# Five DMA issue sites moved from the SyncE queue to the ScalarE queue in a transformer layer of five stages

## The chip, the cores and the metric

One Trainium2 chip, eight cores. Each core runs the same program on its own batch element; nothing is exchanged between them. The time of a run is the device time of its slowest core, in microseconds. A core has TensorE (PE), VectorE (DVE), ScalarE (ACT), GpSimd (POOL) and SyncE (SP); each takes its instructions in program order, and they meet only through semaphores. A transfer is issued by an instruction in one engine's stream and counts up a semaphore when its data has landed.

## The reference, cut to what matters

```python
# x: (8, 4096, 1024) f32, one batch element per core
x = x + 0.5 * ffn(layernorm(x))        # ffn: 3 cycles of a 1024-1024-512-256-1 net that
                                       # gives a coupling, then out += coupling * twist(out)
x = x + attn(layernorm(x))
x = x + 0.5 * ffn(layernorm(x))

def attn(h):                           # causal linear attention, chunk by chunk
    q, k, v = h @ w_q.T, h @ w_k.T, h @ w_v.T
    sq, sk = elu(q) + 1, elu(k) + 1
    A = (sq_i @ sk_i.T) * mask         # inside a chunk
    num = A @ v_i + sq_i @ S           # S += sk_i.T @ v_i after each chunk
    den = A.sum(-1) + sq_i @ z         # z += sk_i.sum()
    local = num / clip(den)
    mem = (sq @ memory) / clip(sq @ memory_norm)
    return (g * mem + (1 - g) * local) @ w_o.T
```

## The kernel before

Each core holds 4096 tokens as 8 blocks (`NBLK`) of 512 (`T`), with the 1024 features as 8 tiles (`DT`) of 128 partitions. Five stages follow each other, each in a `DBlk` that all engines leave together: P0, p1, P2, P3, p4. p1 and p4 are the two feed-forward passes, P3 makes the mean for the second one; the change touches none of these three.

`DBlk` only records what each engine is told to do and writes it out per engine, in the order in which the Python code emitted it. So the order within one engine's stream is the order of the `@blk.<engine>` functions in the source, whatever loop they stand in. `wait_ge` is an instruction of the stream too: all that stands behind it on that engine waits with it. `Slot` remembers the semaphore value at which a buffer is free, and `slot.wait(q)` emits that wait. For ScalarE, VectorE and GpSimd, `_Guard` puts a `drain` ahead of an instruction whose operands the same engine has just written or read (class `_Guard`; nearly all instructions carry line L97 or L206 in the profile, the helpers' own lines, so tiles tell them apart).

**P0** (from line 601) prepares weights and transposes the input. `emit_weight_load` brings the 14 strips of `gw1`, `gw2`, `gw3` through two f32 buffers (SP loads, VectorE casts). Then five 1024x1024 matrices are made bf16 in DRAM (`awq`, `awk`, `awv`, `awm`, `awo`), 40 strips of 512 KB: load into `wstage_a` (issued on SP, L667), cast on ScalarE into `wcast_bf`, store (issued on SP, L686). Behind them in SP's stream stand the block loop's load `x0t<-hs` and its store `x0f<-stg`, eight of each; in ScalarE's stream the block's `Square` into `xq0_bf`, on which VectorE's `sqc` sum waits. VectorE makes a cast and a `sumc` sum of the block before that.

**P2** (from line 1363) is the attention. Blocks go in pairs: `emit_lnq(b)`, `emit_lnq(b+1)`, `emit_tra` and `emit_zupd` of both, then `emit_pb`, `emit_sup`, `emit_wo` of b, then the same three of b+1.

- `emit_lnq`: SP loads `x_sb`; layer norm on all engines gives `xn_p2`; then for q and for k eight strips `it` of 128 output features. For a strip, a 256 KB transfer brings the weights into one of two slots of `wq_strip` or `wk_strip` (issued on SP, L1578, once the matmuls of strip it-2 have freed the slot), TensorE waits for it and for the PSUM slot and runs 8 matmuls into `pA_`, ScalarE makes `t_rb`, `a_sb`, `t_eb` from that, GpSimd adds them into `sq_bf` or `sk_bf`. ScalarE's strip waits for the strip's matmuls and for GpSimd's addition of the strip before (`t_eb` has one buffer). After the 16 strips come 64 matmuls for v, whose weights are resident.
- `emit_tra`: transposes, A, denominators; ends with four small ScalarE operations on `row1`, `row2` and a broadcast by TensorE.
- `emit_pb`: eight strips `et` of `memory`, into the same two slots as `wq_strip` (SP, L1838), and from block 1 on a ScalarE cast `S_bfs<-S_f` per strip; 20 or 12 matmuls per strip.
- `emit_wo`: eight strips of `wo_strip` (SP, L1977), 8 matmuls each, VectorE adds into `x_sb`; then SP stores `x2f<-x_sb` once the last addition is done. That store stands in SP's stream ahead of the first `memory` strip of the next `emit_pb`.

The source order around the strip's transfer in `emit_lnq`, the same before and after:

```python
for it in range(DT):
    @blk.sync     # the queue that the change replaces
    ...           # slot wait, dma_start of strip it
    @blk.tensor
    ...           # wait for the strip and the PSUM slot, 8 matmuls of strip it
    @blk.scalar
    ...           # wait for these matmuls; t_rb, a_sb, t_eb of strip it
    @blk.gpsimd
    ...           # sq_bf or sk_bf of strip it
```

Of the kernel before, what the change touches and what calls it, by code (L numbers as in the profile page):

```python
# [104 lines left out]
def build_program(dump=None):  # L105
# [111 lines left out]
    def GS(blk):  # L217
        return blk.scalar
# [11 lines left out]
    with st:  # L230
# [370 lines left out]
        with ExitStack() as p0s, nc.named_scope("P0"):  # L601
# [50 lines left out]
            with DBlk() as blk:  # L652
# [5 lines left out]
                for wsrc, wdst in [(wqT, awq), (wkT, awk), (wvT, awv),  # L658
                                   (memw, awm), (woT, awo)]:
                    for kt in range(DT):  # L660
                        slot = nstrip % 2
                        nstrip += 1
                        sw = s_wlda2[slot]
                        sst = s_wst2[slot]
                        free_at = wslot_free.get((id(wstage_a), slot))

                        @blk.sync  # L667
                        def _(q, kt=kt, slot=slot, free_at=free_at, wsrc=wsrc, sw=sw):
                            if free_at is not None:
                                q.wait_ge(s_wcast_a.h, free_at)  # L670
                            q.dma_start(out=wstage_a[:, slot, :],
                                        in_=wsrc[kt * 128:(kt + 1) * 128, :])\
                                .then_inc(sw.h, 16)
                        sw.v += 16

                        @GS(blk)
                        def _(s, kt=kt, slot=slot, sw=sw, ld=sw.v, sst=sst, st=sst.v):
                            s.wait_ge(sw.h, ld)
                            if st >= 16:
                                s.wait_ge(sst.h, st)  # L680
                            s.copy(out=wcast_bf[:, slot, :], in_=wstage_a[:, slot, :])\
                                .then_inc(s_wcast_a.h, 1)
                        s_wcast_a.v += 1
                        wslot_free[(id(wstage_a), slot)] = s_wcast_a.v

                        @blk.sync  # L686
                        def _(q, kt=kt, slot=slot, wc=s_wcast_a.v, wdst=wdst, sst=sst):
                            q.wait_ge(s_wcast_a.h, wc)
                            q.dma_start(out=wdst[kt * 128:(kt + 1) * 128, :],
                                        in_=wcast_bf[:, slot, :]).then_inc(sst.h, 16)  # L690
                        sst.v += 16
# [671 lines left out]
        with ExitStack() as ps, nc.named_scope("P2"):  # L1363
# [68 lines left out]
            with DBlk() as blk:  # L1432
# [10 lines left out]
                def emit_lnq(b):  # L1443
# [3 lines left out]
                    @blk.sync  # L1447
                    def _(q, b=b, slot=slot, s_ld=s_ld):
                        xslot[slot].wait(q)
                        xslot_sc[slot].wait(q)  # L1450
                        q.dma_start(
                            out=x_sb[:, slot, :, :],
                            in_=x1f[:, :, b * T:(b + 1) * T].rearrange("dt p t -> p dt t"),
                        ).then_inc(s_ld.h, 16)
# [115 lines left out]
                    for which, wst, wsem2, wslot2, dram_w, dst in (  # L1570
                            ("q", wq_strip, s_wq2, wq_slot, awq, sq_bf),
                            ("k", wk_strip, s_wk2, wk_slot, awk, sk_bf)):
                        for it in range(DT):
                            psl = it % 2
                            wsl = it % 2
                            wsem = wsem2[wsl]

                            @blk.sync  # L1578
                            def _(q, b=b, it=it, wsl=wsl, wsem=wsem, wst=wst,
                                  dram_w=dram_w, wslot2=wslot2):  # L1580
                                wslot2[wsl].wait(q)
                                q.dma_start(
                                    out=wst[:, wsl, :, :],
                                    in_=dram_w[:, it * 128:(it + 1) * 128]
                                    .rearrange("(dt p) f -> p dt f", p=128))\
                                    .then_inc(wsem.h, 16)
                            wsem.v += 16
                            w_ld = wsem.v

                            @blk.tensor  # L1590
                            def _(te, b=b, it=it, psl=psl, wsl=wsl, xn=xn_done,
                                  wsem=wsem, wl=w_ld, wst=wst, which=which):
                                if it == 0 and which == "q":
                                    te.wait_ge(s_ve.h, xn)
                                te.wait_ge(wsem.h, wl)
                                pAs[psl].wait(te)
                                for dt in range(DT):
                                    i = te.matmul(
                                        out=pA_[:, psl, :],
                                        lhsT=wst[:, wsl, dt, :],  # L1600
                                        rhs=xn_p2[:, b % 2, dt, :],
                                        start=(dt == 0), stop=(dt == DT - 1))
                                i.then_inc(s_te.h, 1)
                            s_te.v += 1
                            mm_done = s_te.v
                            wslot2[wsl].set(s_te)

                            @blk.scalar
                            def _(s, it=it, psl=psl, mm=mm_done, po_prev=s_po.v):
                                s.wait_ge(s_te.h, mm)  # L1610
                                trb_slot[it % 2].wait(s)
                                if po_prev:
                                    s.wait_ge(s_po.h, po_prev)
                                s.activation(out=t_rb[:, it % 2, :], in_=pA_[:, psl, :],
                                             func=AF.Relu)
                                s.activation(out=a_sb[:, :], in_=pA_[:, psl, :],
                                             func=AF.Relu, scale=-1.0)
                                s.activation(out=t_eb[:, :], in_=a_sb[:, :],
                                             func=AF.Exp, scale=-1.0).then_inc(s_sc.h, 1)
                            s_sc.v += 1  # L1620
                            elu_done = s_sc.v
                            pAs[psl].set(s_sc)

                            @blk.gpsimd
                            def _(g, b=b, it=it, el=elu_done, dst=dst, which=which):
                                g.wait_ge(s_sc.h, el)
                                if it == 0:
                                    (sqbf if which == "q" else skbf)[b % 2].wait(g)
                                g.tensor_tensor(out=dst[:, b % 2, it, :],
                                                in0=t_rb[:, it % 2, :],  # L1630
                                                in1=t_eb[:, :], op=ALU.add)\
                                    .then_inc(s_po.h, 1)
                            s_po.v += 1
                            trb_slot[it % 2].set(s_po)
                        if which == "q":
                            st2[(b, "sq")] = s_po.v
                        else:
                            st2[(b, "sk")] = s_po.v
# [189 lines left out]
                def emit_pb(b):  # L1828
# [3 lines left out]
                    for et in range(DT):  # L1832
# [2 lines left out]
                        msl = et % 2  # L1835
                        msem = s_wm2[msl]

                        @blk.sync  # L1838
                        def _(q, et=et, msl=msl, msem=msem):
                            wm_slot[msl].wait(q)  # L1840
                            q.dma_start(
                                out=mem_strip[:, msl, :, :],
                                in_=awm[:, et * 128:(et + 1) * 128]
                                .rearrange("(dt p) f -> p dt f", p=128))\
                                .then_inc(msem.h, 16)
# [123 lines left out]
                def emit_wo(b):  # L1969
                    slot = b % 2  # L1970
                    O_done = st2[(b, "O")]
                    for ft in range(DT):
# [1 line left out]
                        wsl = ft % 2  # L1974
                        swo = s_wo2[wsl]

                        @blk.sync  # L1977
                        def _(q, b=b, ft=ft, wsl=wsl, swo=swo):
                            wo_slot[wsl].wait(q)
                            q.dma_start(  # L1980
                                out=wo_strip[:, wsl, :, :],
                                in_=awo[:, ft * 128:(ft + 1) * 128]
                                .rearrange("(et p) f -> p et f", p=128))\
                                .then_inc(swo.h, 16)
# [310 lines left out]
```

## Time and profile before

| | us |
|---|---|
| median of 2 runs | 5508.16 (5482.45 and 5533.86) |
| the profiled execution's own time | 5498.2 |
| its span (core 1, the slowest) | 5496.6 |
| spans of all cores | 5408.8 to 5496.6 |
| busy in the span: PE, DVE, ACT, POOL | 2747.1, 1710.0, 1260.0, 222.3 |
| P0, p1, P2, P3, p4 (from the times at which the stages' first transfers are issued) | about 550, 1419, 1651, 350, 1527 |

The profile is one execution. Busy time counts instructions of the datapaths; waits and the issue of transfers are not in it. A line of the timeline gives start, length, engine, operation, tiles and, in brackets, how long the engine sat idle before it and what released it. PEclk is the granted TensorE clock as a share of 2.4 GHz, so 0.50 is 1.2 GHz.

### The profile page before, as it was taken

To read this page: it belongs to the slowest core of one execution; us is meant where nothing else is said; L and a number is where in the kernel's file an instruction comes from. 1 tells how busy PE (TensorE), PEld (TensorE's weight loads), DVE (VectorE), ACT (ScalarE), POOL (GpSimd) and SP (SyncE) were. 2 spreads that over 40 slices of the span, in tenths; PEclk is the share of its full clock that TensorE was granted. 3 is DMA by queue.
4 is the path that set the end of the run, shared out by engine and by line. 5 is a ranking of instruction groups with operands and counts; after the bars stand their busy time and mean duration, and the time that the engine had idled before them with its cause. 6 is when DMAs were issued, how large, how long until landed. Compare 5 with 4: busy or idle time off the path is not lost. (4 is left out here: it accounts for less than half of the span.)

```text
span 5496.6 us, 35069 instructions; the slowest of 8 cores (5408.8 to 5496.6 us)
## 1 busy us (share of the span) xinstructions
PE 2747.1 (50%) x10855; PEld 1137.4 (21%) x10855; DVE 1710.0 (31%) x2383; ACT 1260.0 (23%) x1457; POOL 222.3 (4%) x203
## 2 busy tenths in 40 slices
PE   0022255564555636756856756733146355454564
PEld 0011021221222212312312312310012122222222
DVE  0055323324233222322322322335331422323323
ACT  1111132232232323022123122111132122232231
POOL 0000000000000001111111111100000000000000
PEclk9965577776777878888888888865577667676676
DMA  3432200001000022231222231232200100100000
GB/s 117 146 122 107 96 0 31 31 0 61 0 31 16 14 74 54 62 83 40 61 75 49 60 81 44 56 97 77 96 0 0 42 19 2 60 0 31 16 0 31
DMA packets 356484, 272.82 MB, mean 50 GB/s; under 512 B 271285, under 2 KB 273361, under 8 KB 356306
## 3 DMA queue, kind: packets, MB, share of 16 engines
q1 hardware_dynamic: 356306, 270.59, 16.3%
q8 instruction: 94, 1.54, 0.1%
q14 instruction: 84, 0.69, 0.0%
HBM read 192.96 MB, written 77.59 MB: 49 GB/s over the span
## 5 line engine op out<-in xcount | busy, mean ns | idle before, releaser
L206 PE MATMUL p1pH<-p1xnp,p1cw 128*128 128x512 bf16 x1536 | 386.8, 418 | 267.8 <-DVE p1outf L97 265.9
L206 PE MATMUL p4pH<-p4xnp,p4cw 128*128 128x512 bf16 x1536 | 413.8, 440 | 213.8 <-DVE p4outf L97 210.5
L206 PE MATMUL ptr<-idf,x0t 128*128 128x128 f32 x256 | 58.7, 402 | 455.6 <-DMA x0t<-hs 357.1
L206 PEld LDWEIGHTS p1pH<-p1xnp,p1cw 128*128 128x128 bf16 x1536 | 160.4, 106 | 499.3 <-issue 353.7
L206 PEld LDWEIGHTS p4pH<-p4xnp,p4cw 128*128 128x128 bf16 x1536 | 166.2, 110 | 466.3 <-issue 383.0
L97 DVE TENSOR_SCALAR p4crow<-row,c 1x512 bf16<-1x512 f32 x24 | 12.8, 533 | 797.5 <-ACT row L97 797.5
L97 DVE TENSOR_SCALAR p1crow<-row,c 1x512 bf16<-1x512 f32 x24 | 12.8, 533 | 743.8 <-ACT row L97 743.8
L206 PE MATMUL p4pG<-p4h,p4cw 128*128 128x512 bf16 (+1 forms) x816 | 202.0, 406 | 57.5 <-ACT p4h L97 57.5
L206 PE MATMUL pA_<-xn_p,wq_strip 128*128 128x512 bf16 x512 | 135.3, 415 | 169.8 <-DVE xn_p L97 108.0
L97 ACT ACTIVATE p4h<-p4pH,b1c 128x512 bf16<-128x512 f32 x192 | 132.3, 689 | 380.0 <-PE p4pH L206 378.9
L206 PE MATMUL p1pG<-p1h,p1cw 128*128 128x512 bf16 (+1 forms) x816 | 183.8, 379 | 58.0 <-ACT p1h L97 58.0
L97 ACT ACTIVATE p1h<-p1pH,b1c 128x512 bf16<-128x512 f32 x192 | 132.3, 689 | 333.4 <-PE p1pH L206 332.4
L97 DVE CAST v_bf<-pB_ 128x512 bf16<-128x512 f32 x64 | 44.3, 692 | 491.5 <-PE pB_ L206 491.5
L97 POOL TENSOR_TENSOR sq_bf<-t_rb,t_eb 128x512 bf16<-128x512 bf16 x64 | 73.6, 1151 | 2580.3 <-ACT t_eb L97 2446.1
L97 ACT CAST p4xnp<-p4outf 128x4096 bf16<-128x4096 f32 x24 | 86.4, 3601 | 387.0 <-DVE p4outf L97 387.0
L97 ACT ACTIVATE row<-row 1x512 f32<-1x512 f32 x80 | 50.3, 628 | 530.9 <-DVE row L97 528.6
L206 PE MATMUL pA_<-xn_p,wk_strip 128*128 128x512 bf16 x512 | 120.7, 378 | 97.9 <-ACT t_eb L97 97.9
L97 ACT ACT_TABLE_LOAD x37 | 47.5, 1283 | 478.5 <-DMA x_sb<-x2f 127.2
L97 ACT ACTIVATE t_rb<-pA_ 128x512 bf16<-128x512 f32 x128 | 76.5, 598 | 349.9 <-PE pA_ L206 175.2
L206 PE MATMUL p1pR<-xb_bf,ones_col_bf 128*1 128x512 bf16 x64 | 28.6, 628 | 250.5 <-ACT xsq_bf L97 250.5
L97 ACT CAST p1xnp<-p1outf 128x4096 bf16<-128x4096 f32 x24 | 86.4, 3601 | 292.9 <-DVE p1outf L97 292.9
L206 PE MATMUL pD_<-xn_bf,wo_strip 128*128 128x512 bf16 x512 | 129.0, 404 | 48.7 <-DMA wo_strip<-awo 40.5
(218 smaller groups left out, 4431.8 us busy)
## 6 DMA issues: line engine op xcount, KB each, us to landing
x_sb<-x2f SPq DMA_DIRECT2D x12, 2048.0 KB, 9.1
x0t<-hs SPq DMA_DIRECT2D x8, 2048.0 KB, 12.8
x0f<-stg SPq DMA_DIRECT2D x8, 2048.0 KB, 7.8
x_sb<-x1f SPq DMA_DIRECT2D x8, 2048.0 KB, 11.2
wq_strip<-awq SPq DMA_DIRECT2D x64, 256.0 KB, 3.3
wk_strip<-awk SPq DMA_DIRECT2D x64, 256.0 KB, 3.2
wq_strip<-awm SPq DMA_DIRECT2D x64, 256.0 KB, 3.1
wo_strip<-awo SPq DMA_DIRECT2D x64, 256.0 KB, 3.3
```

The lines of the kernel that those rows point to most:

```text
L97: res = fn(*args, **kw)
L206: i = getattr(e, name)(*a, **kw)
```

## The change

Five functions that issue transfers go from `blk.sync` to `blk.scalar`, at the same place in the source: the load and the store of P0's 40 weight strips, and in P2 the strips of q and k, of `memory` and of `w_o`. That is 40 + 40 issues in P0 and 128 + 64 + 64 in P2. Their waits go with them. No transfer, buffer, semaphore or matmul changes. SP keeps `gw`, `x0t`, `x0f`, `wv_sb`, `x_sb` and `x2f`.

```diff
@@ -664,7 +664,7 @@   P0, load of a weight strip
-                        @blk.sync
+                        @blk.scalar
                         def _(q, kt=kt, slot=slot, free_at=free_at, wsrc=wsrc, sw=sw):
                             if free_at is not None:
                                 q.wait_ge(s_wcast_a.h, free_at)
@@ -683,7 +683,7 @@   P0, store of a weight strip
-                        @blk.sync
+                        @blk.scalar
                         def _(q, kt=kt, slot=slot, wc=s_wcast_a.v, wdst=wdst, sst=sst):
                             q.wait_ge(s_wcast_a.h, wc)
                             q.dma_start(out=wdst[kt * 128:(kt + 1) * 128, :],
@@ -1575,7 +1575,7 @@   P2, emit_lnq, strips of q and k
-                            @blk.sync
+                            @blk.scalar
                             def _(q, b=b, it=it, wsl=wsl, wsem=wsem, wst=wst,
                                   dram_w=dram_w, wslot2=wslot2):
                                 wslot2[wsl].wait(q)
@@ -1835,7 +1835,7 @@   P2, emit_pb, strips of memory
-                        @blk.sync
+                        @blk.scalar
                         def _(q, et=et, msl=msl, msem=msem):
                             wm_slot[msl].wait(q)
                             q.dma_start(
@@ -1974,7 +1974,7 @@   P2, emit_wo, strips of w_o
-                        @blk.sync
+                        @blk.scalar
                         def _(q, b=b, ft=ft, wsl=wsl, swo=swo):
                             wo_slot[wsl].wait(q)
                             q.dma_start(
```

## Rows read from the trace of the kernel before

**Rows 1.** Attention stage: length; busy PE, PEld, DVE, ACT, POOL; clock; DMA share; GB/s.
```profile
1969.00:3620.00 1651.00, 1069.53 (x4568) 441.39 (x4568) 479.08 (x672) 351.96 (x497) 220.93 (x192) 0.85 0.25 63
```

**Rows 2.** Waits of PE in the attention stage: total, times, longest, us.
```profile
PE pA_ L206 <- ACT t_eb L97: 141.8, 97, 2.0
...
PE pA_ L206 <- DMA wq_strip<-awm: 44.6, 6, 10.6
```

**Rows 3.** Timeline of SP alone, block 1's third q strip being issued.
```profile
2120.58 0.36 SPq L206 DMA_DIRECT2D wq_strip<-awq  x1
```

**Rows 4.** Timeline, strips of block 1 up to the v matmuls.
```profile
2116.93 5.77 PE L206 MATMUL pA_<-xn_p,wq_strip 128*128 128x512 bf16 x16 [13.42 <-DVE xn_p L97]
...
2120.71 0.60 ACT L97 ACTIVATE t_rb<-pA_ 128x512 bf16<-128x512 f32 x1 [21.92 <-PE pA_ L206]
2121.21 0.59 ACT L97 ACTIVATE a_sb<-pA_ 128x512 f32<-128x512 f32 x1
...
2123.82 1.89 PE L206 MATMUL pA_<-xn_p,wq_strip 128*128 128x512 bf16 x8 [1.11 <-DMA wq_strip<-awq]
2123.88 0.60 ACT L97 ACTIVATE t_rb<-pA_ 128x512 bf16<-128x512 f32 x1 [1.38 <-POOL sq_bf L97]
...
2125.22 0.63 ACT L97 ACTIVATE t_eb<-a_sb 128x512 bf16<-128x512 f32 x1
...
2168.61 13.98 PE L206 MATMUL pB_<-wv_sb,xn_p 128*128 128x512 bf16 x64
```

**Rows 5.** Granted clock by stretch, block 0's first q strip and its later strips.
```profile
2018.00:2022.00 4.00, 3.78 (x9) 1.31 (x10) 0.00 (x0) 0.11 (x1) 0.00 (x0) 0.50 0.00 0
...
2030.00:2070.00 40.00, 22.23 (x96) 8.41 (x95) 0.00 (x0) 20.55 (x34) 13.78 (x12) 1.00 0.42 107
```

**Rows 6.** The broadcast matmuls behind gaps of 4.6 to 5.2 us: durations ns; clock.
```profile
L206 PE MATMUL pD_<-row,ones_row_f x64: 1052/1056/1188, 2000.8 to 3458.9; 1*128 1x512 f32 x64
...
PE pD_ L206 <- ACT row L97: 36.6, 8, 4.6
...
1999.00:2005.00 6.00, 3.75 (x4) 1.16 (x4) 1.00 (x2) 0.78 (x2) 0.00 (x0) 0.50 0.00 0
```

**Rows 7.** Strip transfers: KB each, median us to landing; and minimum, median, maximum.
```profile
wq_strip<-awq SPq DMA_DIRECT2D x64, 256.0 KB, 3.3
...
DMA to landing us min/median/max: 2.8/3.1/14.9
```

**Rows 8.** Timeline, end of block 0's emit_wo and start of block 1's emit_pb.
```profile
2285.87 0.36 SPq L206 DMA_DIRECT2D wo_strip<-awo  x1
...
2289.05 1.89 PE L206 MATMUL pD_<-xn_bf,wo_strip 128*128 128x512 bf16 x8 [0.74 <-DMA wo_strip<-awo]
2291.09 0.69 DVE L97 TENSOR_TENSOR x_sb<-x_sb,pD_ 128x512 f32<-128x512 f32 x1 [1.94 <-PE pD_ L206]
2291.85 0.36 SPq L206 DMA_DIRECT2D x2f<-x_sb  x1
2292.30 4.34 SPq L206 DMA_DIRECT2D wq_strip<-awm  x2
...
2301.58 3.57 PE L206 MATMUL pA_<-sq_bf,S_bfs 128*128 128x512 bf16 x8 [10.63 <-DMA wq_strip<-awm]
```

**Rows 9.** Timeline of the first stage: gw strips, the 40 weight strips, block 0.
```profile
16.27 20.76 SPq L206 DMA_DIRECT2D wstage<-gw  x14
...
37.08 0.42 SPq L206 DMA_DIRECT2D wstage0a<-wqT  x1
...
265.12 1.05 ACT L97 CAST wcast_bf<-wstage0a 128x1024 bf16<-128x1024 f32 x1 [4.65 <-DMA wstage0a<-woT]
...
275.28 3.62 ACT L97 ACTIVATE xq_bf<-x0t 128x4096 bf16<-128x4096 f32 x1 [9.11 <-DMA x0t<-hs]
...
281.83 4.41 DVE L97 TENSOR_REDUCE sqc<-xq_bf 128x4 f32<-128x4096 bf16 x1
```

## The prediction

> **What bounds the kernel now.** I read the stage table first, then the waits inside the attention stage, then its timeline, because four of the five moved sites are there. The stage lasts 1651 us and TensorE is busy for 1070 us of it, ScalarE for 352 us and GpSimd for 221 us [rows 1]. No engine is full, so order and waits set the time. What the reader should see in the waits of TensorE: the largest item, 141.8 us in 97 waits, ends with ScalarE's `t_eb`, which gives back a PSUM slot in the q and k strips; transfers end only small waits, except the first `memory` strip of a block, with 10.6 us at the longest [rows 2]. The strips of q and k run two deep today. SP issues strip it+2 as soon as the matmuls of strip it are done, while TensorE works on strip it+1 and ScalarE is one strip behind. The 15 steps and the last strip's matmuls together take 2168.61 - 2116.93 = 51.7 us in block 1 [rows 4], about 3.4 us a strip: the loop of ScalarE's three operations and GpSimd's addition. The transfer, about 3.1 us from issue to landing [rows 7], is nearly hidden in it.
>
> **The change part by part: q and k strips.** No instruction is added. What moves is where the issue stands. On SP only other issues stood ahead of it. In ScalarE's stream the issue of strip it+1 stands behind `t_rb`, `a_sb` and `t_eb` of strip it, and the first of these waits for the matmuls of strip it. So the transfer of strip it+1 can't start before the matmuls of strip it have ended and ScalarE has come through them, and the matmuls of strip it+1 wait for that transfer. Two slots remain, but only one is ever being filled. The new loop closes over four pieces:
>
> - matmuls start to `t_rb` start. With the clock at 1.2 GHz it is 2120.71 - 2116.93 = 3.78 us [rows 4]; at 2.4 GHz the same 8 matmuls took 2291.09 - 2289.05 = 2.04 us to VectorE's answer [rows 8].
> - `t_rb` start to `t_eb` start: 2125.22 - 2123.88 = 1.34 us [rows 4]. The guard puts a drain ahead of `t_eb`, so ScalarE's instruction stream doesn't come past this point sooner.
> - `t_eb` start to issue. No transfer is issued on ScalarE in this trace, so I bound it. The floor is 0: `a_sb` started 0.50 us after `t_rb`, which lasted 0.60 us [rows 4], so the stream hands on an instruction and does not stop until it has ended. The ceiling is the whole of `t_eb`, 0.63 us, plus a hop of about 0.1 us. I take 0.1 us, nearer to the row that shows the overlap.
> - issue to matmuls: 2123.82 - 2120.58 = 3.24 us in the one place where the strip was late [rows 3, 4]; the landings have minimum 2.8 and medians of 3.1 and 3.3 us [rows 7]. An issue by ScalarE isn't in the trace; SP's took 0.36 us, which is inside the landing [rows 3]. I take 3.1 us, with 2.8 and 3.3 as ends.
>
> The Trainium skill (Perfetto Trace Analysis, "DVE / Act Engine Instruction") has the sequencer free for its next instruction once it has pushed one into the wait queue. By that rule the third piece is near 0.1 us, and by the other reading, an issue behind a finished `t_eb`, it is 0.7 us; the difference over 120 steps is 76 us, which the fourth rival below carries from rows alone.
>
> Which clock? Today it is at 0.50 for the first strip of a block and at 1.00 for the others, with TensorE idle for at most 2.0 us ahead of a strip [rows 2, 5]. In the new loop TensorE would idle about 0.1 + 1.34 + 0.1 + 3.1 = 4.6 us after each strip. The nearest rows are the broadcast matmuls behind idle times of 4.6 us and more: all 64 took 1052 ns or longer, and the clock over one such place is 0.50 [rows 6]. So the clock has fallen by the time such a gap ends. The first strip ran all of its 8 matmuls at 0.50 [rows 5], so one strip's work does not bring it back in time. I take 1.2 GHz for all strips.
>
> A step is then 3.78 + 1.34 + 0.1 + 3.1 = 8.3 us. A block has 16 strips. The first one is issued ahead of the 13 us of layer norm and is hidden, so 15 steps count, 15 x 8.32 = 124.8 us, plus 3.4 us for the matmuls of the last strip until v starts: 128.2 us against 51.7 us. That is +76.5 us a block, **+612 us** for eight. GpSimd's addition, 220.93 / 192 = 1.15 us [rows 1], is over long before the next `t_rb`. The slot wait that moves along finds its slot free already, so nothing behind it on ScalarE is held up. The v matmuls need no strip but stand behind k's in TensorE's stream, so they cover nothing.
>
> **Memory and w_o strips.** Here ScalarE's stream holds nothing that waits for the current strip. The cast `S_bfs` of a strip waits for the same freeing as the transfer of the strip, two strips back. The transfer still starts then, and the cast follows at most 0.4 us later. Cost 0 within the runs of strips; the cover is a strip's 16 to 20 matmuls, about 4 us at 1.89 us for 8 [rows 4], against 3.1 us of transfer. For an even block the first memory strip will stand behind `emit_tra`'s four operations on `row1` and `row2`; the cover is TensorE's broadcast, 3.75 us [rows 6].  If the cover were gone, 3.1 us would be paid per block. In `emit_wo` ScalarE has no other work and does what SP did; behind its last slot wait stand only the next block's casts: 0.
>
> There is a gain at the turn from `emit_wo(b)` to `emit_pb(b+1)`. SP could not issue the first memory strip until the last addition was done and the `x2f` store, 2 MB, was issued in front of it: issued at 2292.30, matmuls at 2301.58, TensorE idle for 10.6 us [rows 8]. On ScalarE that strip stands right behind the last `w_o` issue, which went out at 2285.87 [rows 8], so it lands at about 2289.6, before the last `w_o` matmuls end. Four such turns, 42 us [rows 2]. The clock would not fall there either: 8 matmuls in 3.57 us instead of 1.89 us, about 1.7 us a turn or 7 us. Then the store meets the third memory strip in the transfers; I take back 5 us. Together **-44 us**, ends -25 and -50.
>
> **P0.** The 40 strips are serial today (load, cast, store, next load) and stay so on ScalarE: from 37.08 to 266.17 they take 5.7 us each [rows 9]. But they no longer stand behind the 14 gw strips: 37.08 - 16.27 = 20.8 us earlier. And `x0t` of block 0 no longer stands behind them on SP, so its transfer, VectorE's cast and the `sumc` sum are done by then. Today `sqc` starts 281.83 - 266.17 = 15.7 us after the last cast; then only `Square`, 3.6 us, is left, which gives 12.0 us. Of 32.8 us I give 5 back to transfers that now run side by side: **-28 us**, ends -10 and -33. The unknown cost of an issue on ScalarE would appear here 80 times; at 0.1 us each that is 8 us and inside the ends. The block loop after that is unchanged.
>
> **The sum.** +612 - 44 - 28 = +540 us. Made against the profiled execution, 5498.2 us: 6038 us. The median of the two runs is 5508 us, so 9.6% above it; about 2% is what a measurement of this kernel can tell from no change.
>
> **The rivals.**
>
> 1. *The clock stays up or comes back within a strip.* A step is 2.04 + 1.34 + 0.1 + 3.1 = 6.58 us, 15 of them and 1.9 us are 100.6 us, +48.9 us a block, +391 us in all, and 5817 us. For it: between strips today the clock stays at 1.00 although TensorE works little more than half the time [rows 5]. Against it: rows 6. A mixture lies between 5817 and 6038. Chance 17%, of which 7 points lie above 5930.
> 2. *Only the seat of the issue changes* (not slower). If ScalarE's stream could take the issue ahead of the wait in `t_rb`, or a transfer were short enough, every strip would still land under the loop of 3.4 us. What is left are the gains, 5498 - 72 = 5426 us, within 2%. The Trainium skill (DMA: Bandwidth & Descriptors, "Issuing engines are not separate DMA queues") says that transfers issued by different engines run on the same 16 DMA engines and that spreading them saves only the time to initiate them; by that rule alone the change would be near nothing. For it: the issue takes only 0.36 us [rows 3]. Against it: one engine keeps its order, and the shortest landing of 2.8 us [rows 7] comes after the matmuls. It decides from the point at which a step costs less than 72 / 120 = 0.6 us more than today, and the cheapest step I can build from rows, 2.04 + 1.34 + 0 + 2.8 = 6.2 us, costs 2.8 us more. Chance 3%.
> 3. *The turns and P0 give nothing back*, because store and strips collide: 612 us alone, 6110 us. In my range; it has no chance of its own and is part of the forecast's spread.
> 4. *The issue waits until `t_eb` has ended.* 0.63 us x 120 = +76 us, 6114 us. For it: no row has such an issue. Against it: the overlap of rows 4. Chance 15%. Together with landings of 3.3 us (0.2 x 120 = 24 us) or a slower issue it goes over 6130 us; 5 of the 15 points lie there.
>
> **How the numbers follow.** The forecast (1.2 GHz, issue at dispatch) has 65%; its own spread is 36 us down and 24 us up for landings of 2.8 and 3.3 us, and some 20 to 40 us for the two gains, so about 5985 to 6090. The range 5930 to 6130 leaves out 3 + 10 + 5 = 18%. Faster by over 2%: 1%, for a gain nothing in the profile shows; within 2%: 3%, rival 2 less that; slower by over 2%: 96%.
>
> **What would show each step right or wrong.** In the timeline of the changed kernel: TensorE's wait at `pA_` should be ended by the transfers of `wq_strip` and `wk_strip`, 120 times with 4.5 to 5 us each, where today it is ended by `t_eb`, and the stretch from a block's first q matmul to its v matmuls a clock of 0.50; the issue should stand at the start of `t_eb` and not after its end. That stretch should take 128 us. The wait of 10.6 us at the four turns should be gone, and block 0's `sqc` should start near 254 us. It would be wrong if the issue were taken early (steps of 3.4 us), if the clock held (steps of 6.6 us), or if an issue on ScalarE cost much more than 0.36 us, which P0's steps of 5.7 us would show alone.

## The result, and the profile after

The changed kernel takes 6005 us (median of 11 runs), against 5498 us of the kernel before (median of 10 runs beside it). The ratio is 1.103, with a 95% interval from 1.098 to 1.108. Some executions of every version here, before and after alike, run a few per cent longer with a lower clock on the cores of one die; the two medians include them, the ratio leaves them out, and so do the comparisons below.

The first view is that of the cores, here cores 1 and 5 of the kernel before (core 1 ended last):

```profile
core 1: 5496.6 us, clock 0.757
...
core 5: 5435.4 us, clock 0.773
```

and cores 3 and 5 of the changed kernel (core 3 ended last):

```profile
core 3: 6001.6 us, clock 0.732
...
core 5: 5992.9 us, clock 0.731
```

Slowest against slowest the difference is 505 us; on core 5 it is 557.5 us. Before any reading of the change, this difference of 52 us has to be explained. Nearly all of it lies in the last stage, which the change doesn't touch: cores 1 and 5 of the kernel before issue the stage's first `p4xsb` load at 3952.7 and 3943.5 us, 9 us apart, and end 61 us apart. (The stage's own first transfer, `p4wst`, is issued at 3931.8 us on core 1, so p4 takes about 1565 us and P3 about 312, not the 1527 and 350 of the table above.) One of the groups of TensorE's instructions in that stage, on core 1 and then on core 5 (instructions, busy us, mean ns of one, idle time before them):

```profile
L206 PE MATMUL p4pG<-p4h,p4cw 128*128 128x512 bf16 (+1 forms) x816 | 202.0, 406 | 57.5 <-ACT p4h L97 57.5
```

```profile
L206 PE MATMUL p4pG<-p4h,p4cw 128*128 128x512 bf16 (+1 forms) x816 | 183.8, 379 | 57.4 <-ACT p4h L97 57.4
```

On core 1 the same matmuls took 406 ns instead of 379; the changed kernel has 379 ns here on its slowest core too. The clean size of the change is therefore that of core 5, +557 us, and the ratio agrees with it: 6005 / 1.103 = 5444 us, which is 561 us less.

The attention stage of the changed kernel, core 3 (length; busy PE, PEld, DVE, ACT, POOL; clock; DMA share; GB/s), which answers to [rows 1]:

```profile
1953.00:4177.00 2224.00, 1248.17 (x4568) 472.14 (x4568) 478.97 (x672) 351.30 (x497) 220.66 (x192) 0.73 0.18 47
```

The stage grew from 1651 to 2224 us. ScalarE and GpSimd are as busy as before in microseconds (351 and 221). TensorE is busy for 179 us more with the same 4568 matmuls, because its clock in the stage went from 0.85 to 0.73. The rest is waiting. The waits of TensorE in it (total, times, longest), which answer to [rows 2]:

```profile
PE pA_ L206 <- DMA wk_strip<-awk: 310.4, 64, 5.6
PE pA_ L206 <- DMA wq_strip<-awq: 272.0, 56, 5.6
...
PE pD_ L206 <- DMA wo_strip<-awo: 46.0, 36, 3.1
...
PE pA_ L206 <- DMA wq_strip<-awm: 7.5, 6, 2.8
```

There are 64 + 56 = 120 waits for q and k strips, (310.4 + 272.0) / 120 = 4.85 us each. The wait for `t_eb`, 141.8 us before, is gone from the list, and the waits for memory strips fell from 44.6 to 7.5 us.

The timeline of block 0's second and third q strip shows one step:

```profile
2007.64 0.63 ACT L97 ACTIVATE t_eb<-a_sb 128x512 bf16<-128x512 f32 x1
2007.66 0.37 ACTq L206 DMA_DIRECT2D wq_strip<-awq  x1
...
2010.97 3.57 PE L206 MATMUL pA_<-xn_p,wq_strip 128*128 128x512 bf16 x8 [4.58 <-DMA wq_strip<-awq]
...
2014.70 0.60 ACT L97 ACTIVATE t_rb<-pA_ 128x512 bf16<-128x512 f32 x1 [6.43 <-PE pA_ L206]
...
2016.03 0.63 ACT L97 ACTIVATE t_eb<-a_sb 128x512 bf16<-128x512 f32 x1
2016.10 0.37 ACTq L206 DMA_DIRECT2D wq_strip<-awq  x1
...
2019.13 3.57 PE L206 MATMUL pA_<-xn_p,wq_strip 128*128 128x512 bf16 x8 [4.59 <-DMA wq_strip<-awq]
```

From one strip's matmuls to the next: 3.73 us to `t_rb`, 1.33 to `t_eb`, 0.07 to the issue, 3.03 to the matmuls, 8.16 us together. The mean over the 120 such steps of this core is 8.39 us: 3.75, 1.33, 0.07 and 3.24. In [rows 4] the same stretch was about 3.4 us. The issue stands 0.02 to 0.07 us behind the start of `t_eb`, while that is still running.

### The profile page after: what moved, and what is told of

It reads as the page before. It is cut to its first block and busy times, and to the rows that moved or that the text cites. A ratio compares the mean times of both kernels' runs of the same rounds, so it can differ in the third digit from the quotient of the medians.

```text
span 6001.6 us, 35069 instructions; the slowest of 8 cores (5957.1 to 6001.6 us)
## 1 busy us (share of the span) xinstructions
PE 2868.3 (48%) x10855; PEld 1154.1 (19%) x10855; DVE 1709.9 (28%) x2383; ACT 1257.5 (21%) x1457; POOL 222.1 (4%) x203
## 5 line engine op out<-in xcount | busy, mean ns | idle before, releaser
L206 PE MATMUL p1pH<-p1xnp,p1cw 128*128 128x512 bf16 x1536 | 386.8, 418 | 267.9 <-DVE p1outf L97 265.9
L206 PE MATMUL p4pH<-p4xnp,p4cw 128*128 128x512 bf16 x1536 | 389.0, 420 | 213.8 <-DVE p4outf L97 210.5
L206 PE MATMUL pA_<-xn_p,wq_strip 128*128 128x512 bf16 x512 | 226.5, 621 | 380.0 <-DMA wq_strip<-awq 272.0
L206 PE MATMUL pA_<-xn_p,wk_strip 128*128 128x512 bf16 x512 | 226.1, 620 | 310.4 <-DMA wk_strip<-awk 310.4
L206 PE MATMUL ptr<-idf,x0t 128*128 128x128 f32 x256 | 55.5, 383 | 443.9 <-DVE stg L97 296.0
L206 PEld LDWEIGHTS p1pH<-p1xnp,p1cw 128*128 128x128 bf16 x1536 | 160.3, 106 | 499.3 <-issue 353.9
L206 PEld LDWEIGHTS p4pH<-p4xnp,p4cw 128*128 128x128 bf16 x1536 | 160.6, 106 | 447.3 <-issue 303.1
L206 PE MATMUL p1pG<-p1h,p1cw 128*128 128x512 bf16 (+1 forms) x816 | 183.8, 379 | 57.8 <-ACT p1h L97 57.8
L206 PE MATMUL p4pG<-p4h,p4cw 128*128 128x512 bf16 (+1 forms) x816 | 183.8, 379 | 57.3 <-ACT p4h L97 57.3
L206 PEld LDWEIGHTS pA_<-xn_p,wq_strip 128*128 128x128 bf16 x512 | 65.3, 136 | 547.0 <-issue 547.0
L206 PEld LDWEIGHTS pA_<-xn_p,wk_strip 128*128 128x128 bf16 x512 | 65.3, 136 | 471.2 <-issue 471.2
L206 PE MATMUL p1pR<-xb_bf,ones_col_bf 128*1 128x512 bf16 x64 | 28.6, 627 | 251.2 <-ACT xsq_bf L97 251.2
```

The source lines that it names most:

```text
L206: i = getattr(e, name)(*a, **kw)
```

## The experiments

Each edit is against the kernel before or the changed kernel, as said; all of them compute the whole. Where spans are compared, they are those of core 5, of which the kernel before has 5435.4 us and the changed kernel 5992.9 us. "P2" below is the time from the issue of the `wv_sb` load to the issue of the last `x2f` store, on core 5: 3602.4 - 1967.8 = 1634.6 us before, 4155.8 - 1944.5 = 2211.3 us in the changed kernel. Between executions of one kernel with the same clock on core 5 its span differs by up to 15 us (5423.5 to 5438.1 in one series of the kernel before), and each span and P2 below is from one profiled execution; so a difference of a few us between two spans says nothing. P2 is steadier: in the version that moves only P0's sites it came out at 1634.8 us, against 1634.6 before.

### Only the q and k strips, and all but them

From the kernel before, one site moved (L1578), and then the four others (L667, L686, L1838, L1977):

```
-                            @blk.sync
+                            @blk.scalar
                             def _(q, b=b, it=it, wsl=wsl, wsem=wsem, wst=wst,
```

> Only the issues of the q and k strips go to ScalarE; P0, memory and w_o strips stay on SP. Theory (order): all of the loss is in these 128 issues, because the transfer of a strip stands behind the elementwise work of the strip before. In the changed kernel's trace the stretch from a block's first q matmul to its v matmuls is 129 us against 52 us, eight times, so +619 us over the kernel before, and the turns (10.6 us each) and P0 stay as they were: about 6060 to 6120 us, ratio 1.11 to 1.125. Rival (many small costs): if the loss came partly from ScalarE having 336 issues in all, this kernel would be clearly faster than the changed one, below 5950 us.

> The complement: P0, memory and w_o strips on ScalarE, q and k strips on SP. Theory (order): no transfer stands behind work that waits for it, and the two gains remain, about 42 us at the turns and 18 to 23 us in P0: 55 to 65 us below the kernel before, ratio 0.985 to 0.992, slower clock phases aside. Rival (an issue costs more on ScalarE): 208 issues at even 0.3 us of lost ScalarE time would eat the gain, ratio 1.00 or above.

The q and k strips alone gave a ratio of 1.122 (1.111 to 1.132) and a span of 6052.7 us: +617. The other four sites alone gave 0.989 (0.987 to 0.991) and a span of 5371.2 us: -64. The sum, +553, is within 5 us of the whole change, so the parts hardly disturb each other. The forecast for q and k alone had a time of 6060 to 6120 us, and two executions took 6056 and 6058, just below; the rival's 5950 is out. With all but q and k moved, the kernel is a little faster than the one it started from, by 1.1%. Its waits of TensorE in the attention stage:

```profile
PE pA_ L206 <- ACT t_eb L97: 138.7, 95, 2.0
...
PE pD_ L206 <- DMA wo_strip<-awo: 45.2, 32, 3.2
```

The old bound of the q and k strips is back, and the wait for memory strips has left the top of the list.

### Is it the engine, or the place in its order?

The first of two tests leaves all issues on ScalarE, but issues strip n+2 ahead of `t_rb` of strip n, right after the wait for its matmuls, and strips 0 and 1 of a block up front. From the changed kernel (cut):

```
                             def _(s, it=it, psl=psl, mm=mm_done, po_prev=s_po.v, n=n):
                                 s.wait_ge(s_te.h, mm)
+                                if n + 2 < 2 * DT:
+                                    issue_strip(s, n + 2)
                                 trb_slot[it % 2].wait(s)
```

> All five sites on ScalarE as in the changed kernel, but the issue of q or k strip n+2 stands in ScalarE's stream ahead of t_rb of strip n instead of behind t_eb of strip n+1 (strips 0 and 1 of a block up front). Same engine, same transfers, same buffers, two strips deep again. Theory (order): the loop is back at 3.4 us a strip and the time that of e2_all_but_qk within 10 us, ratio 0.985 to 0.995. Rival (the engine: an issue by ScalarE is itself expensive, or its queue is slower): most of the 500 us stays, ratio above 1.05.

The span was 5368.9 us, 2 us from that of the version with q and k on SP. More executions with the same clock on core 5 read 5372.1, 5375.0 and 5380.0 us, against 5370.6 and 5374.4 of that version. P2 took 1591.2 us, against 1591.4 there. The timeline (core 5) of two steps:

```profile
2003.36 0.37 ACTq L206 DMA_DIRECT2D wq_strip<-awq  x1
...
2003.83 1.89 PE L206 MATMUL pA_<-xn_p,wq_strip 128*128 128x512 bf16 x8 [0.62 <-ACT t_eb L97]
...
2006.60 0.37 ACTq L206 DMA_DIRECT2D wq_strip<-awq  x1
...
2007.24 1.89 PE L206 MATMUL pA_<-xn_p,wq_strip 128*128 128x512 bf16 x8 [1.52 <-ACT t_eb L97]
```

The same engine, the same 128 issues of 0.37 us, the step 3.4 us, and TensorE waits for `t_eb` as it did before. The issues of ScalarE cost nothing that can be seen in P2.

The second test is the opposite: every issue stays on SP, but SP gets ScalarE's order. From the kernel before:

```
                                 wslot2[wsl].wait(q)
+                                if prev_elu is not None:
+                                    q.wait_ge(s_sc.h, prev_elu)
```

> Kernel before, with every issue still on SP, but each q/k strip's issue (but a block's first) also waits until ScalarE has finished t_eb of the strip before, which is where the issue stands in ScalarE's order in the changed kernel. Nothing is left out. Theory (the order costs, not the engine): the step is that of the changed kernel, 8.3 us, plus the rest of t_eb that ScalarE's own issue doesn't wait for (0.63 us) and a hop to SP: about 8.9 to 9.0 us a strip, TensorE waits 120 times for the strips about 5.2 us at a granted clock of 0.50, and the spans on the undisturbed die grow by (8.95 - 3.4) x 120, some 665 to 700 us, to about 6110 to 6140. Rival (ScalarE's queue is itself slow, or issuing takes its time from the activations): on SP the wait is harmless or costs only its own 1 to 2 us a strip, spans below 5700.

The ratio was 1.131 (1.127 to 1.135), the span of core 5 6129.5 us and that of the slowest core 6138.7, both inside what the theory of order gave (6110 to 6140) and far from the rival's 5700. Its waits of TensorE (core 5):

```profile
PE pA_ L206 <- DMA wk_strip<-awk: 357.5, 64, 7.0
PE pA_ L206 <- DMA wq_strip<-awq: 306.6, 56, 6.3
```

That is 5.5 us a wait, 0.7 us more than on ScalarE: SP waits for the end of `t_eb` and issues 0.71 us after its start, where ScalarE's own issue stood 0.07 us behind it (means of 120). So the loss comes with the order on either engine, and with a good order it is absent on either.

### Is the clock in the step?

From the changed kernel, 12 matmuls of 128x512 that nobody reads, behind each q or k strip but a block's last, into a PSUM bank that is free there:

```
                                 i.then_inc(s_te.h, 1)
+                                if not (which == "k" and it == DT - 1):
+                                    te.wait_ge(s_wld.h, w_ready)
+                                    pBs[0].wait(te)
+                                    for r in range(NFILL):
+                                        te.matmul(out=pB_[:, 0, :], ...)
```

> The changed kernel with 12 more matmuls (128x512, bf16, results thrown away) behind the 8 of each q or k strip but the last, so TensorE works through about 2.6 of the 4.6 us in which it waits for the next strip. Output unchanged. Theory (clock): the granted clock stays at or near 1.00 in the strips, the 8 matmuls take 1.9 instead of 3.6 us and a step 6.6 instead of 8.3 us: up to 200 us faster than the changed kernel, about 5800 to 5880 us. Rival (the clock is a bystander, the step is set by the transfer and ScalarE alone): 12 more matmuls a strip change nothing or cost, 6000 us or more.

TensorE got 1440 matmuls more to do, and the span of core 5 fell from 5992.9 to 5794.0 us. The timeline of core 3 and, behind it, the view by stretches (columns as above):

```profile
2008.95 1.89 PE L207 MATMUL pA_<-xn_p,wq_strip 128*128 128x512 bf16 x8 [2.37 <-DMA wq_strip<-awq]
...
2010.68 2.75 PE L207 MATMUL pB_<-xn_p,wv_sb 128*128 128x512 bf16 x12
...
2015.65 1.89 PE L207 MATMUL pA_<-xn_p,wq_strip 128*128 128x512 bf16 x8 [2.22 <-DMA wq_strip<-awq]
```

```profile
2002.00:2062.00 60.00, 40.29 (x180) 16.93 (x180) 0.00 (x0) 16.41 (x27) 10.33 (x9) 1.00 0.18 40
```

The step is 6.70 us here (L207 is L206 of the others, one line further down), the strip's matmuls take 1.89 us, and the granted clock is 1.00, that is 2.4 GHz. It doesn't hold everywhere: 112 of the 128 strips ran in 1.89 us, and the mean step is 6.92 us. In the changed kernel the clock over one strip's matmuls and over the gap behind them reads 0.50 each, 1.2 GHz:

```profile
2010.90:2014.60 3.70, 3.57 (x8) 1.02 (x8) 0.00 (x0) 0.00 (x0) 0.00 (x0) 0.50 0.00 0
2014.60:2019.10 4.50, 0.00 (x0) 0.00 (x0) 0.00 (x0) 1.82 (x3) 1.15 (x1) 0.50 0.26 58
```

Of the four pieces of the step (means of 120 on core 5), only the first changed, from 3.75 to 2.29 us; the other three are 1.33, 0.07 and 3.23 us, as without the filling. So where the clock is low it costs about 1.7 us of the 8.4, and filling the gaps brought back 189 us in the eight stretches from q to v, 199 us in the whole span. The rest of the loss stays as it is, whatever the clock.

### The landing as a term of the step

From the changed kernel, the weights for q, k, memory and w_o are kept strip by strip in DRAM, so that a strip's load reads 2 KB a partition in one piece, and the stores of P0 write pieces of 256 B instead:

```
-        awq = nc.dram_tensor("awq", [D, D], BF16, kind="Internal").ap()
+        awq = nc.dram_tensor("awq", [DT, 128, DT, 128], BF16, kind="Internal").ap()
...
-                                    in_=dram_w[:, it * 128:(it + 1) * 128]
-                                    .rearrange("(dt p) f -> p dt f", p=128))\
+                                    in_=dram_w[it])\
```

> Changed kernel, with the four cast weights q, k, memory and w_o kept strip by strip in DRAM, so that each strip's load reads one run of 2 KB a partition instead of 8 of 256 B; the 32 stores of P0 that write them scatter 256 B runs instead. Nothing is left out. Theory (the strip's landing is a term of the 8.3 us step, one for one): the landing falls from 3.0 to at most 2.7 us, the span by 120 x (3.0 - landing) or more, 36 to 60 us, to 5940 to 5965, and TensorE's waits for strips fall by the same. Rival A (landing is fixed cost, not packets): landing and span unchanged within 5 us. Rival B (stores of small runs in P0 cost more than this gains): last cast of the weights later than 259 us, span not below 6001.

The median landing fell from 3.0 to 2.6 us:

```profile
wq_strip<-awq ACTq DMA_DIRECT2D x64, 256.0 KB, 2.6
wk_strip<-awk ACTq DMA_DIRECT2D x64, 256.0 KB, 2.6
```

Core 5's span fell by 55.5 us to 5937.4, P2 by 72.9 us to 2138.4. The stretch from q to v took 122.7 us a block on average against 129.3, which is 53 us over eight blocks, or 0.44 us a step, and the mean landing of the q and k strips went down by 0.43 us (3.00 to 2.57): in this order the landing goes into the time one for one. The ratio to the kernel before, 1.103 (1.101 to 1.106), doesn't show the gain, as the slowest cores of two of its three executions ran at a lower clock; three of the four executions have core 5 at 5936.4 to 5940.9 us. Rival B was half right. The weight casts of P0 ended 20 us later (the last started at 274.0 instead of 253.6 us on core 5), and P2 began 19.3 us later; it only didn't outweigh the gain.

### The gains one by one

Two runs take the P0 sites and the memory site from the kernel before, one at a time (the edit is `@blk.sync` to `@blk.scalar` at L667 and L686, or at L1838).

> Kernel before with only the load and store of P0's weight strips on ScalarE. Nothing is left out. Theory: the first x0 load starts 33 us earlier, about half of it given back to the collision of the side-by-side loads: block 0's first sqc (its end of P0) 15 to 20 us earlier, and the whole the same -15 to -23 us, since what follows is a chain. Rival (later waits of P1 take the gain up): below 5 us in the whole.

> Kernel before with only the memory strips of emit_pb issued by ScalarE. Nothing is left out. Theory: the 10.6 us wait of TensorE for the first two memory strips at the change of block goes in 7 turns (gain 5 to 7 us each, since the w_o strips and the x_sb load move closer): -35 to -45 us, spans of the undisturbed die near 5395. Rival (the gain of the turns is a whole-kernel effect of w_o's issue): here within 10 us of the kernel before.

P0 alone: the first `sqc` on core 5 at 262.3 us instead of 281.7, P2 begins 14.6 us earlier, and the span is 5421.1 us, -14 us. The first is as forecast. For the end the one profiled execution is a poor witness: four more with core 5 at the same clock read 5411.9 to 5417.7 us, and the kernel before beside them had a median of 5438 there, so the gain lies between 14 and 26 us, where -15 to -23 was forecast. The memory site alone missed what I expected of it: ratio 0.998 (0.996 to 1.000), span 5415.9 us, -20 instead of -35 to -45, and P2 went down by 24.2 us, where all four sites together took 43.2 us off it (1591.4 us). Where the rest went is in the timeline of the turn, core 5, memory strips on ScalarE and w_o strips still on SP:

```profile
2289.70 0.36 SPq L206 DMA_DIRECT2D x2f<-x_sb  x1
...
2290.15 4.61 SPq L206 DMA_DIRECT2D wo_strip<-awo  x2
...
2292.87 0.37 ACTq L206 DMA_DIRECT2D wq_strip<-awm  x1
...
2300.88 2.42 PE L206 MATMUL pA_<-sq_bf,S_bfs 128*128 128x512 bf16 x8 [4.10 <-DMA wq_strip<-awm]
```

With the memory strips off its queue, SP is free to issue the first two w_o strips of the next block straight behind the store. They and the 2 MB of the store are under way when the third memory strip is asked for, and TensorE waits 4.10 us for that one; it took 7.6 us to land, the longest of its kind in this run. With the w_o site moved as well, the same place reads:

```profile
2270.37 0.36 SPq L206 DMA_DIRECT2D x2f<-x_sb  x1
...
2273.54 0.37 ACTq L206 DMA_DIRECT2D wq_strip<-awm  x1
...
2279.42 1.89 PE L206 MATMUL pA_<-sq_bf,S_bfs 128*128 128x512 bf16 x8 [1.96 <-ACT S_bfs L97]
```

The w_o strips now stand behind ScalarE's casts and come later. The third memory strip still took 5.4 us beside the store, but it was there by the end of the cast, which now ends the wait, of 1.96 us. All four such turns look alike: TensorE's wait there was 10.6 us before, 4.1 with the memory site moved and 1.96 with w_o moved as well. In TensorE's waits of P2, 8 of the 19 us lie with the memory strips (20.2 us with the memory site alone; 4.3, and 7.8 for the casts, with all four sites), some 7 with the w_o and q strips, the rest in its busy time. That the w_o pair, and not the store alone, delays the strip is argued from these two timelines; no run held back just that pair.

### Two steps further

The best version so far (all sites but q and k moved) still waits 45 us for w_o strips, and at each load of a block's activations, whose 2 MB take 12.5 us to land (median of `x0t` in P0, core 5). The first run lends the w_o strips 2, 3, 6 and 7 the two buffers of `wk_strip`, idle at that time (first cut). The second one (second cut) also asks for a block's activations one block earlier in P0, and in P2 right behind the `x2f` store of the block that had the buffer.

```
+                        lent = ft % 4 >= 2
+                        swo = (s_wk2 if lent else s_wo2)[wsl]
+                        wo_buf = wk_strip if lent else wo_strip
```

```
+                    if b == 0:
+                        emit_x0_load(0)
+                    if b + 1 < NBLK:
+                        emit_x0_load(b + 1)
```

> The version with P0, memory and w_o strips on ScalarE and q/k strips on SP (5372.9 us of span), and w_o strips 2, 3, 6, 7 of a block loaded into the two buffers of wk_strip, which are idle then: four w_o strips ahead instead of two. Nothing is left out. Theory: TensorE's waits for w_o strips (43 us, 38 times, at most 3.2) are there because a w_o strip's 1.8 us of matmuls don't cover its landing of 3.6 with two buffers, and with four they do: 45 -> below 10 us, span -35 to -43 us, to about 5333. Rival: four loads side by side land slower and collide with the x2f store and x_sb load of the turns, so the waits come back there: within 10 us of 5373.

> As the run before (four w_o strips ahead), and besides each block's activations are asked for one block earlier: in P0 block b+1's x0t ahead of block b's store, in P2 block b+2's x_sb right behind block b's x2f store. Nothing is left out. Theory: each P0 block waits 12.7 us for the landing of its x0t, seven of them go (up to -90 us), and three of P2's block pairs wait some 13 us for x_sb (-40): span -100 to -130 us against the run before, to about 5205 to 5235. Rival: P0's blocks are held by the store's buffer or by ScalarE's and VectorE's own work, so that the load is hidden anyway: -10 to -50 us.

With four w_o strips under way, their wait went from 45.2 us in 32 to

```profile
PE pD_ L206 <- DMA wo_strip<-awo: 0.6, 1, 0.6
```

and the span to 5324.6 us on core 5 (-47; -35 to -43 was forecast). With the loads ahead, the span of core 5 is 5184.8 us, the whole 5191.7 us in the median of 6 runs, and the ratio to the kernel before 0.957 (0.953 to 0.960). P2 then starts at 1856.8 instead of 1945.3 us (-88.5, forecast up to -90) and lasts 1490.3 instead of 1543.7 us (-53, forecast -40). The -140 us of the span against the run before lie beyond the forecast of -100 to -130. This version beats both kernels.

## Why the prediction was right, point by point

- **The q and k strips, +612 us.** Right in mechanism and size. The stretch from a block's first q matmul to its v matmuls was 128.2 us in the forecast; on core 5 the eight blocks took 128.8 to 129.8 us, where they had taken 51.4 to 52.2, and the sum over the eight is +621 us. The four pieces, 3.78, 1.34, 0.1 and 3.1 us, came out as 3.75, 1.33, 0.07 and 3.25 in the mean of that core's 120 steps, so the piece from issue to matmuls is the one that was set too low, by 0.15 us; the landings of these strips range from 2.8 to 3.8 us. The 120 waits are there with 4.85 us each (4.5 to 5 was said), and the experiment on ScalarE with strips issued ahead shows that the order alone carries them.
- **The clock.** Most strips ran their 8 matmuls in 3.57 us, at 1.2 GHz, as said. It was not all of them: 109 of 128 did on core 3, the others took 3.20 to 3.54 us, and the clock over block 0's stretch (2003 to 2131 us) reads 0.59 and not the 0.50 that was said. The prediction's "at most 2.0 us" of idle time ahead of a strip today overlooks one of 2.3 us that a q strip's transfer ended. The run with filled gaps gives the term alone, 6.92 us a step on average and 6.70 in the one shown, against the 6.58 of the first rival. That rival had nearly the right price and the wrong condition.
- **The issue behind `t_eb`.** ScalarE's issue was taken at the start of `t_eb`, 0.02 to 0.07 us behind it, so the fourth rival (+76 us) is out; SP in ScalarE's order, which has to wait for the end, shows what it would have cost: 139.2 us from q to v on average, 9.9 us a block or 79 us in all over the changed kernel. The rule of the Trainium skill that was set beside this term (Perfetto Trace Analysis, "DVE / Act Engine Instruction") agrees with the trace: the issue begins while `t_eb`, 0.63 us long, is still running.
- **Only the seat of the issue changes.** Out as a forecast for this change (-72 us forecast, +557 measured), but right about the issuing engine as such: with strips issued ahead, ScalarE's issues and SP's differ by 0.2 us in P2. For those strips the Trainium skill's rule (DMA: Bandwidth & Descriptors, "Issuing engines are not separate DMA queues") fits the runs. Its other half, that a second issuing engine saves only the time to initiate a transfer, doesn't: the four other sites gave 64 us by no longer standing behind what else SP had to wait for and issue. That an issue takes a place in the order of the engine's other work is what decided, both ways. (The chances for "not slower" add up to 4%, where the only rival for it has 3%; a slip of one point.)
- **Memory and w_o strips, -44 us.** On core 5 P2 grew by 576.7 us, of which 621 are the q and k strips, so the rest gave 44 us; with q and k left out it gave 43.2 us, too. The sum of the part was right, its split was not: it put all of it down to the memory strips and the w_o site at zero. The memory site alone gave 24 us, and the other 19 came only with the w_o site moved as well; that it gives them by holding its first strips back from the turn is argued from the timelines above, not shown. The turn in the changed kernel (core 3), which answers to [rows 8], has no gap before the first memory strip; at the third one TensorE waits 1.97 us:

```profile
2424.16 0.55 ACTq L206 DMA_DIRECT2D wq_strip<-awm  x1
...
2427.09 1.89 PE L206 MATMUL pD_<-xn_bf,wo_strip 128*128 128x512 bf16 x8 [0.22 <-DMA wo_strip<-awo]
...
2428.81 1.89 PE L206 MATMUL pA_<-sq_bf,S_bfs 128*128 128x512 bf16 x8
...
2429.89 0.36 SPq L206 DMA_DIRECT2D x2f<-x_sb  x1
```

- **P0, -28 us.** Too much, and in relative terms the term that was sized worst. Core by core, the first `sqc` started 15.7 to 26.3 us earlier than before, 21.3 in the mean, 22.8 on core 5. On core 3, whose rows follow, it was to start near 254 us and started at 264.12, 17.7 us earlier than in [rows 9], which are of core 1. Its two halves there: the tail behind the last cast gave 11.4 us (12.0 was said), but the head start of 20.8 us shrank to 265.12 - 258.86 = 6.3 us at the last cast. So the transfers side by side took back 14.5 us on this core (and 9.4 on core 5, whose last cast came 11.4 us earlier), where I had given 5. The rows of the changed kernel that answer to [rows 9] show who pays:

```profile
16.26 30.94 SPq L206 DMA_DIRECT2D wstage<-gw  x14
16.27 0.40 ACTq L206 DMA_DIRECT2D wstage0a<-wqT  x1
...
47.25 0.42 SPq L206 DMA_DIRECT2D x0t<-hs  x1
47.53 0.40 ACTq L206 DMA_DIRECT2D wstage0a<-wqT  x1
...
58.57 1.04 ACT L97 CAST wcast_bf<-wstage0a 128x1024 bf16<-128x1024 f32 x1 [11.54 <-DMA wstage0a<-wqT]
...
258.86 1.04 ACT L97 CAST wcast_bf<-wstage0a 128x1024 bf16<-128x1024 f32 x1 [4.44 <-DMA wstage0a<-woT]
...
264.12 4.42 DVE L97 TENSOR_REDUCE sqc<-xq_bf 128x4 f32<-128x4096 bf16 x1 [196.65 <-ACT xq_bf L97]
```

  The gw loads took 30.9 us instead of 20.8, and the fifth weight strip, asked for 0.3 us behind the 2 MB of `x0t`, kept ScalarE waiting for 11.5 us, some 7 us more than a strip alone (4.6 us, the median before); another 6 us went in the three strips before it, beside the gw loads, with waits of 6.0 to 7.2 us. The forecast had seen a small collision and not that the strip chain is serial, so that each lateness in it stays. Undisturbed, a strip's step on ScalarE is still 258.86 - 253.37 = 5.5 us: the issue costs no more there.
- **The sum.** +540 us was forecast against the profiled execution of 5498.2 us, so 6038; the median is 6005. On core 5 the stages give -23 us up to the start of P2, +577 in P2 (+621 for q and k, -44 for the rest) and +4 behind it, 557.5 us together, so the sum was 17.5 us low: 9 from the q and k strips, 5 from P0, 4 from stages for which nothing was forecast. The forecast time was still 33 us high, because the execution it was added to had lost 52 us in its last stage to a lower clock on cores 0 to 3, while core 5 of the same execution stood at 5435 us. The two errors are of opposite sign and the second one is the larger; that the time came as close as 33 us is partly luck, the sum of +540 is not.

## What to carry to other kernels

Ask of a moved transfer what it now stands behind, not which engine issues it: a load that fills the next buffer must be issued ahead of the wait for the current one, or two buffers work as one. When a site leaves a queue, look at what that queue can now issue earlier, and what that will collide with; a serial chain keeps every collision. Add a forecast to the cores that nothing disturbed, by the view of the cores, and not to the slowest one alone.

## What the runs showed of the hardware that I had not expected

More work on TensorE made the kernel shorter: 1440 discarded matmuls took 199 us off the span of core 5, because with them between the strips 112 of 128 strips ran at 2.4 GHz. And on core 3 ScalarE waited 11.5 us instead of 4.6 for one 512 KB weight strip of P0 that was asked for 0.3 us behind a 2 MB load on another queue; on the other cores the same strip's wait was 4.6 to 11.3 us. So a small load can pay for much of a large one's transfer.
